# A new order of the opening: buffers filled first, the first sequence's keys split and bounced ahead of its queries, queries read in two halves of eight heads

## The chip, the cores and the metric

The kernel runs on the eight cores of one Trainium2 chip at once. No core talks to another: each computes the result of its own sequence, and repeats for all eight sequences the part of the first layer that decides how many tokens an expert has taken before. The metric is the device time of the slowest core in microseconds (us). The median of 3 runs of the kernel before is 352.73 us (352.0 to 352.75).

## The reference, cut to what matters

The input is `x` (8 sequences, 256 tokens, 128 features), a context of the same shape, and distances (8, 256, 256). Two layers follow each other:

```
x = x + L0_attn(layernorm(x))                     # gated recurrence along the tokens, 256 states
x = x + L0_xattn(layernorm(x), ctx, ctx, dist)    # 16 heads of 8, softmax(q k^T - log(dist) * |scale|)
x = x + L0_ffn(layernorm(x))                      # 8 experts, top 2, capacity counted over all sequences
x = x + L1_attn(layernorm(x))                     # gated linear attention
x = x + L1_xattn(layernorm(x), ctx, ctx)          # mLSTM with 4 heads
x = x + L1_ffn(layernorm(x))                      # 8 experts, top 2
```

The change is in the first sequence of the first two lines: the recurrence (`h = decay * h + input`, a scan), the keys and values from the context, the queries from the normalised result of the recurrence, and the scores of 16 heads.

## The kernel before, in words

Each core holds a list of eight sequences ("slots"), its own first. The work of a slot k is written as generators, one set per engine: `rnn(k)` (norm, three gate products of two halves each, tanh, scan, output product, sum into `x_in`), `proj(k)` (keys, values, norm, queries, and the cut of queries and keys into three bf16 parts), `attention()` (16 units per slot, each two heads of one half of the queries: scores, bias with the minimum taken along the row, exponential, transposes, copy, product with the values) and `outcome(k)`. Every yield carries a time in slots, and `together` always takes the generator whose time is smallest; this alone sets the order of instructions on each engine. `rnn_at` and `proj_at` give the times, `RNN_AHEAD` and `PROJ_AHEAD` shift the first slots. An engine runs its instructions strictly in this order and waits at semaphores.

The scores need a float32 product's precision from bf16 operands. So `q` and `k` of a slot, `qk_f` (128 features x 256 tokens, features ordered by position in the head), are cut into three bf16 parts, `qk_p`, by cast, difference, cast, difference. `bounce_qk(k)` on the SP queue writes the parts to DRAM (`bounce_q`, `bounce_k`), waits until they are there, and reads them back, six transfers of 24 rows and 16 heads, into `qr` and `kr` of 72 rows (nine pairs of parts by 8 features). `scores` of the first unit of a slot waits for all six. One tensor has its row blocks repeated in DRAM and is read in shifted windows; before, this is the queries (`bounce_q[s:s + PARTS]`).

`keep_clock(n)` issues n products of zeros on TensorE into a bank nobody reads; a float32 product of 256 columns shows as two matmul rows (passes) in the profile. `rnn_pack` holds the identity, the gate weights and the output weights of the recurrence, `att_pack` all weights of the attention. Distances of the eight slots are loaded into `nb`, ScalarE takes their logarithm in place (`log_dist`), GpSimd multiplies by the scale (`bias_ready`). In the profile `mix` is one scratch buffer with several uses, among them the gates, the scan's states, `qk_f` and the scores after the bias. The mixture of experts of the first layer is worked off in the later slots, and after the last slot come the second layer's parts.

## Time and profile before

| | |
|---|---|
| median of 3 runs | 352.73 us (352.0 to 352.75) |
| the profiled execution's own time | 351.78 us |
| its span (core 3, the longest of 347.8 to 350.0) | 350.0 us |
| mean granted TensorE clock of the cores | 0.951 to 0.961 |
| busy in the span | TensorE 90%, VectorE 68%, ScalarE 69%, GpSimd 20% |
| chain that ended last | TensorE 63%, VectorE 13%, ScalarE 9%, issue 7%, DMA 4% |

The busy shares are means over stages with different limits; in the first 44 us none of the engines works through. In the rows, a line starts with the time from the span's start and the time that the row covers, then engine, line of the program, operation, the tile written and the tiles read, and the count. In brackets stands how long the engine sat idle before, and who ended it. SPq is SP's queue, which only issues transfers; PEclk is the granted TensorE clock of a stretch, 1.00 for 2.4 GHz and 0.50 for 1.2 GHz.

### The profile page before, as it was taken

What the parts mean: (1) busy time and instruction counts of PE and PEld (TensorE: products, weight loads), DVE (VectorE), ACT (ScalarE), POOL (GpSimd) and SP (SyncE); (2) the same over time, 40 slices, a digit from 0 to 9 for tenths busy, and PEclk for the clock granted to TensorE, in tenths of its full rate; (3) what the DMA queues carried; (4) which work ended last, traced back from release to release, by engine and by line L of the source; (5) the groups of instructions that cost most, each with busy time, mean ns of one, the idle gap of its engine ahead of it and who ended that gap; (6) DMA issues with size and microseconds to landing.
All of it is one profiled execution on the core that took longest, in us unless ns stands there. A gap on an engine that the chain in (4) does not pass through costs nothing.

```text
span 350.0 us, 8391 instructions; the slowest of 8 cores (347.8 to 350.0 us)
## 1 busy us (share of the span) xinstructions
PE 316.4 (90%) x2823; PEld 255.3 (73%) x2823; DVE 238.1 (68%) x974; ACT 241.8 (69%) x559; POOL 69.6 (20%) x94
## 2 busy tenths in 40 slices
PE   5955498999999999999999999999988998898996
PEld 3643375787677877877877877788857786687996
DVE  4165568969989979988978987677638584454212
ACT  1583059999999899999989989987972214305451
POOL 4141232232350241213214113000000130120000
PEclk9698769999999999999999999999999999769999
DMA  6803705926717505705303404934040000000000
GB/s 168 286 1 90 164 3 147 276 79 158 191 51 159 142 12 131 188 21 129 70 1 104 96 1 114 239 90 120 0 122 3 0 0 2 0 0 2 2 2 15
DMA packets 26115, 29.57 MB, mean 84 GB/s; under 512 B 2764, under 2 KB 21460, under 8 KB 24792
## 3 DMA queue, kind: packets, MB, share of 16 engines
q1 hardware_dynamic: 26072, 29.03, 32.8%
q8 instruction: 23, 0.38, 0.5%
q14 instruction: 20, 0.16, 0.2%
HBM read 24.70 MB, written 4.33 MB: 83 GB/s over the span
## 4 chain that ended last, share of the span: by engine, by line
PE 63%; DVE 13%; ACT 9%; issue 7%; DMA 4%; POOL 1%; SPq 1%; DVEq 0%; ACTq 0%; POOLq 0%
PE bank L916 12%; PE bank L1001 8%; PE bank L938 8%; PE bank L836 6%; PE bank L897 5%; PE bank L810 5%; ACT prob L693 4%; PE bank L1185 4%; PE bank L1020 3%; DMA kr<-bounce_k 2%; PE bank L845 2%; PE bank L815 2%; DVE mix L1393 2%; DVE mix L1289 2%; DVE mix L1295 1%
## 5 line engine op out<-in xcount | busy, mean ns | idle before, releaser
L693 ACT ACTIVATE prob<-mix,mneg 128x256 f32<-128x256 f32 x256 | 120.4, 512 | 7.0 <-DVE mneg L1393 6.9
L1393 DVE CUSTOM_DVE_ANT_0 mix<-bank,nb 128x256 f32<-128x256 f32 x256 | 97.2, 418 | 20.4 <-PE bank L897 14.7
L916 PE MATMUL bank<-rnn_pack,prob 128*128 128x128 f32 x512 | 80.7, 280 | 0.1
L680 ACT COPY pT<-bank 128x512 f32<-128x512 f32 x112 | 65.2, 582 | 4.9 <-PE bank L916 4.4
L916 PEld LDWEIGHTS bank<-rnn_pack,prob 128*128 128x128 f32 x512 | 57.0, 141 | 14.7 <-issue 12.0
L897 PE MATMUL bank<-kr,qr 72*128 72x256 bf16 x256 | 49.6, 276 | 2.2 <-DMA kr<-bounce_k 2.0
L938 PE MATMUL bank<-pT,v_pad 128*32 128x128 f32 x1024 | 41.2, 278 | 3.1 <-ACT pT L680 3.0
L938 PEld LDWEIGHTS bank<-pT,v_pad 128*32 128x32 f32 x1024 | 24.3, 109 | 18.7 <-issue 10.6
L810 PE MATMUL bank<-idle_zeros 128*128 128x256 f32 x122 | 32.7, 424 | 2.2 <-POOL phalf L517 1.3
L836 PE MATMUL bank<-n_rnn_xnT,rnn_pack 128*128 128x256 f32 x96 | 31.5, 439 | 2.2 <-ACT mix L649 1.2
L897 PEld LDWEIGHTS bank<-kr,qr 72*128 72x128 bf16 x256 | 25.0, 100 | 8.9 <-DMA kr<-bounce_k 2.2
L1001 PE MATMUL bank<-w_down,hid 128*128 128x128 f32 x256 | 31.1, 275 | 0.0
L1001 PEld LDWEIGHTS bank<-w_down,hid 128*128 128x128 f32 x256 | 30.2, 192 | 0.4
L810 PEld LDWEIGHTS bank<-idle_zeros 128*128 128x128 f32 x122 | 25.8, 217 | 6.5 <-POOL phalf L517 1.3
L649 ACT ACTIVATE mix<-bank,b_rnn_half 128x256 f32<-128x256 f32 x48 | 21.0, 478 | 8.5 <-PE bank L836 8.1
L836 PEld LDWEIGHTS bank<-n_rnn_xnT,rnn_pack 128*128 128x128 f32 x96 | 18.3, 221 | 5.9 <-ACT mix L649 2.6
L792 ACT ACTIVATE hid<-bank,later_pack 128x256 f32<-128x256 f32 x32 | 13.1, 476 | 11.8 <-PE bank L1185 11.7
L1393 DVE DVE_READ_ACCUMULATOR2_ANT mneg<- 128x1 f32 x256 | 21.1, 83 | 0.0
L1675 DVE SCALAR_TENSOR_TENSOR x_e<-bank,gate,x_e 128x128 f32<-128x128 f32 x16 | 5.0, 347 | 20.1 <-PE bank L1001 20.1
L635 ACT COPY n_rnn_xnT<-bank 128x256 f32<-128x256 f32 x10 | 3.8, 380 | 20.1 <-PE bank L815 20.0
L563 POOL TENSOR_TENSOR mix<-mix,qk_p 128x512 f32<-128x512 f32 x7 | 8.1, 1161 | 47.5 <-DVE qk_p L1341 47.5
L845 PE MATMUL bank<-rnn_pack,mix 128*128 128x128 f32 x64 | 9.9, 303 | 8.1 <-DVE mix L1300 8.1
(254 smaller groups left out, 460.2 us busy)
## 6 DMA issues: line engine op xcount, KB each, us to landing
qr<-bounce_q SPq DMA_DIRECT2D x24, 192.0 KB
kr<-bounce_k SPq DMA_DIRECT2D x24, 192.0 KB
w_up<-in_w_up SPq DMA_DIRECT2D x8, 512.0 KB, 8.3
w_down<-in_w_down SPq DMA_DIRECT2D x8, 512.0 KB, 10.0
nb<-in_dist SPq DMA_DIRECT2D x8, 256.0 KB, 6.9
bounce_q<-qk_p SPq DMA_DIRECT2D x8, 192.0 KB, 2.4
bounce_k<-qk_p SPq DMA_DIRECT2D x8, 192.0 KB, 2.5
later_pack<-in_later_pack SPq DMA_DIRECT2D x1, 1028.5 KB
```

The source lines that it names most:

```text
L649: last = nc.scalar.activation(dst[:, e], gate_bank(k, g)[:, e * S:(e + 1) * S], ACT.Tanh, bias=b_rnn_half[:, g * EH + e:g * EH + e + 1], s ...
L680: nc.scalar.copy(pT[:, unit % PT_RING], bank[TURN + unit % 2][:]).then_inc(pT_act.sem, 1)
L693: last = nc.scalar.activation(prob[:, unit % PROB_RING, j], sc[:, unit % SC_RING, j], ACT.Exp, scale=-1.0, bias=mneg[:, k % 2, col:col + 1])
L810: nc.tensor.matmul(bank[idle][:, 0:S], idle_zeros[:, 0:P], idle_zeros[:], start=True, stop=True)
L836: last = nc.tensor.matmul(gate_bank(k, g)[:, half(e)], w_rnn[:, c * P:(c + 1) * P], n_rnn.xnT[:], start=True, stop=True)
L845: last = nc.tensor.matmul(bank[RNN][:, tok(n)], hT[:, e, tok(n)], wd_rnn[:, e], start=(e == 0), stop=(e == EH - 1))
L897: last = nc.tensor.matmul(bank[SCORE + unit % 2][:, half(j)], qr[:, k % 2, h, tok(qt)], kr[:, k % 2, h, :], start=True, stop=True)
L916: last = nc.tensor.transpose(bank[TURN + unit % 2][:, tok(NT * j + kt)], prob[:, unit % PROB_RING, j, tok(kt)], ident[:])
L938: last = nc.tensor.matmul(bank[VALUE][g * GROUP:(g + 1) * GROUP, to:to + P], window, pT[:, unit % PT_RING, tok(NT * j + kt)], start=first, ...
L1001: last = nc.tensor.matmul(to[:, tok(n)], hid[:, e % HID_RING, c, tok(n)], w_down[:, e, c], start=(c == 0), stop=(c == FC - 1))
L1185: last = nc.tensor.matmul(bank[2 * (e % 2) + c2][:, half(c)], w_up[:, e, f:f + P], n_moe.xnT[:], start=True, stop=True)
L1393: last = nc.vector.tensor_tensor_reduce(sc[:, unit % SC_RING, j], bank[SCORE + unit % 2][:, j * S:(j + 1) * S], nb[:, k, qt], 1.0, BIG, AL ...
```

## The change

The opening is no longer made of `rnn(0)` and `proj(0)`: each engine gets an `opening()` that holds the whole of slot 0 up to its scores, with times written in microseconds (`open_at`). `rnn(1)` is placed among it by a table of times, `SECOND_RNN`. `proj(1)` is placed 0.24 of a slot later than before and `rnn(0)`'s rest falls away. In detail:

- GpSimd fills all buffers first. TensorE issues 8 idle products ahead of the first transposes instead of 5, then 4, 10 and 3 at later places (before: 5 and 2).
- The loads are split: the recurrence's output weights leave `rnn_pack`, and what keys, values and queries need forms `row_pack`; distances are loaded in two groups of four, and their logarithms are taken in two groups.
- Keys of slot 0 are computed right behind the first gates and cut, written and read back (five blocks, in shifted windows) before the queries exist. Query parts are written one by one as they are cut, and read in two halves of eight heads; the first unit waits for keys and the first half, the fifth unit for the second half. From now on keys are the ones with repeated blocks in every slot.
- The gates of slot 1 use the two score banks and the first turn bank.

```diff
-RNN_AHEAD = (0.65, 0.10, -0.01)
-PROJ_AHEAD = (-0.05, -0.01, -0.08)
+RNN_AHEAD = (None, None, -0.01)
+PROJ_AHEAD = (None, -0.25, -0.08)
+OPENING_US, SLOT_US = 29.0, 27.0
+SECOND_RNN = {0.05: 7.6, 0.08: 7.7, 0.11: 7.8, 0.19: 10.5, 0.22: 9.7, 0.25: 11.3, 0.27: 11.8, 0.285: 12.2, 0.3: 8.9,
+      0.36: 17.0, 0.375: 17.4, 0.42: 12.7, 0.435: 13.1, 0.45: 17.9, 0.465: 18.3, 0.55: 15.4, 0.565: 15.8,
+      0.6: 19.2, 0.615: 19.6, 0.75: 22.2, 0.76: 22.7, 0.61: 23.2, 0.01: 23.9, 0.5: 24.6, 0.8: 25.7, 0.89: 26.9,
+      0.99: 17.95, 0.97: 18.9}
...
-RNN_PACK = (("ident", (P,)), ("b_rnn", (3 * EH,)), ("w_rnn", (3 * E0,)), ("wd_rnn", (E0 // P, D)))
-ATT_PACK = (("w_x", (4, D)), ("b_xqk", (2,)), ("center", (P,)), ("w_route", (2, NE)), ("wo_nat", (D,)), ("bo_col", (1,)),
+RNN_PACK = (("ident", (P,)), ("b_rnn", (3 * EH,)), ("w_rnn", (3 * E0,)))
+ROW_PACK = (("w_x", (4, D)), ("b_xqk", (2,)), ("bv_row", (D,)))
...
+def open_at(us):
+    return (us - OPENING_US) / SLOT_US
 def rnn_at(k, step):
+    if k == 1:
+        return open_at(SECOND_RNN[round(step, 3)])
...
+    def spread(dst, bounce, shift, slot, arrived, h0=0, h1=H):
+        for s in range(PARTS):
+            rows = slice(s * PARTS * HD, (s + 1) * PARTS * HD)
+            src = bounce[shift * s:shift * s + PARTS].rearrange("a (d h) t -> (a d) h t", h=H)
+            sp.dma_start(dst[rows, slot, h0:h1], src[:, h0:h1]).then_inc(arrived, 16)
+    def k_to_dram(arrived):
+        sp.dma_start(bounce_k[0:PARTS].rearrange("a p t -> p a t"), qk_p[:, 1]).then_inc(arrived, 16)
+        sp.dma_start(bounce_k[PARTS:].rearrange("a p t -> p a t"), qk_p[:, 1, 0:PARTS - 1]).then_inc(arrived, 16)
     def bounce_qk(k):
-        sp.wait_ge(parts_ready.sem, parts_ready.at(k, 1))
-        if k >= 1:
-            sp.wait_ge(qr_in.sem, qr_in.at(k - 1, qr_in.per))
-        sp.dma_start(bounce_q[0:PARTS].rearrange("a p t -> p a t"), qk_p[:, 0]).then_inc(bounced.sem, 16)
-        sp.dma_start(bounce_q[PARTS:].rearrange("a p t -> p a t"), qk_p[:, 0, 0:PARTS - 1]).then_inc(bounced.sem, 16)
-        sp.dma_start(bounce_k.rearrange("a p t -> p a t"), qk_p[:, 1]).then_inc(bounced.sem, 16)
-        sp.wait_ge(bounced.sem, bounced.at(k, 48))
+        sp.wait_ge(parts_ready.sem, k)
+        if k == 1:
+            sp.wait_ge(first_qr[0], 32 * PARTS)
+            sp.wait_ge(first_qr[1], 16 * PARTS)
+        else:
+            sp.wait_ge(qr_in.sem, qr_in.at(k - 2, qr_in.per))
+        sp.dma_start(bounce_q.rearrange("a p t -> p a t"), qk_p[:, 0]).then_inc(bounced.sem, 16)
+        k_to_dram(bounced.sem)
+        sp.wait_ge(bounced.sem, bounced.at(k - 1, 48))
         if k >= 2:
             sp.wait_ge(s_psum.sem, s_psum.at(k - 2, UNITS))
-        for s in range(PARTS):
-            block_rows = slice(s * PARTS * HD, (s + 1) * PARTS * HD)
-            for dst, src in ((qr, bounce_q[s:s + PARTS]), (kr, bounce_k)):
-                sp.dma_start(dst[block_rows, k % 2], src.rearrange("a (d h) t -> (a d) h t", h=H)).then_inc(qr_in.sem, 16)
+        spread(qr, bounce_q, 0, k % 2, qr_in.sem)
+        spread(kr, bounce_k, 1, k % 2, qr_in.sem)
...
     setup_load(sp, rnn_pack[:], a["rnn_pack"], rnn_weights_in)
     load_x(1)
-    for k in range(SLOTS):
-        sp.dma_start(nb[:, k], a["dist"][k]).then_inc(dist_loaded.sem, 16)
+    setup_load(sp, row_pack[:], a["row_pack"], row_in)
     load_ctx(0)
+    setup_load(sp, wd_rnn[:], a["wd_rnn"], rnn_out_in)
+    load_dist(0)
     setup_load(sp, att_pack[:], a["att_pack"], weights_in)
+    load_dist(1)
     load_ctx(1)
+    sp.wait_ge(k_cut, PARTS)
+    k_to_dram(k_out)
+    load_ctx(2)
+    sp.wait_ge(k_out, 32)
+    spread(kr, bounce_k, 1, 0, first_qr[0])
     load_x(2)
-    load_ctx(2)
-    bounce_qk(0)
+    for part in range(PARTS):
+        sp.wait_ge(q_cut, part + 1)
+        sp.dma_start(bounce_q[part], qk_p[:, 0, part]).then_inc(q_out, 16)
+    sp.wait_ge(q_out, 16 * PARTS)
+    for i in range(2):
+        spread(qr, bounce_q, 0, 0, first_qr[i], i * H // 2, (i + 1) * H // 2)
     load_x(3)
     load_ctx(3)
     bounce_qk(1)
...
+    def opening():
+        yield open_at(0)
+        set_buffers()
+        yield open_at(4.8)
...
+        inverse_root(0, 0)
+        yield open_at(9.3)
+        pool.wait_ge(rnn_tanh.sem, 1)
+        nc.gpsimd.tensor_scalar(decay_f, decay_f, 0.5, 0.5, ALU.mult, ALU.add).then_inc(rnn_decay.sem, 1)
+        yield open_at(10.2)
+        pool.wait_ge(rnn_tanh.sem, 2)
+        nc.gpsimd.tensor_scalar(gate_i, gate_i, 1.0, 1.0, ALU.add, ALU.mult).then_inc(rnn_input.sem, 1)
+        yield open_at(16.5)
+        inverse_root(1, 0)
+        yield open_at(18.3)
+        pool.wait_ge(xn_ready[1].sem, 1)
+        pool.wait_ge(x_rnn.sem, 1)
+        pool.wait_ge(att_setup, 3)
+        nc.gpsimd.tensor_tensor(x_att[:], x_in[:, 0], bo_row[:].unsqueeze(1).to_broadcast([P, NT, D]), ALU.add
+                                ).then_inc(x_kept.sem, 1)
+        yield open_at(22.2)
+        pool.wait_ge(q_cut, PARTS)
+        pool.wait_ge(log_dist.sem, 1)
+        nc.gpsimd.tensor_scalar(nb[:, 0], nb[:, 0], dscale_abs[:, 0:1], None, ALU.mult).then_inc(bias_ready.sem, 1)
...
+    def opening():
+        yield open_at(6.9)
+        turn_out(0, bank[RNN], 0)
+        act.wait_ge(rnn_prepared, 1)
+        for g in range(3):
+            for e in range(EH):
+                gate_tanh(0, g, e)
+        yield open_at(11.0)
+        act.wait_ge(kv_psum.sem, 1)
+        act.wait_ge(row_in, 16 * ROW_LOADS)
+        nc.scalar.activation(qk_f[:, 1], bank[PROJ][:, 0:S], ACT.Identity, bias=b_xqk[:, 1:2]).then_inc(qk_sb.sem, 1)
+        yield open_at(12.0)
+        take_logs(0)
+        yield open_at(18.8)
+        turn_out(1, bank[PROJ], 0)
+        yield open_at(20.0)
+        act.wait_ge(q_psum.sem, 1)
+        act.wait_ge(att_setup, 1)
+        nc.scalar.activation(qk_f[:, 0], bank[PROJ][:, S:2 * S], ACT.Identity, bias=bq_scaled[:, 0:1],
+                             scale=-HD ** -0.5).then_inc(qk_sb.sem, 1)
+        yield open_at(20.5)
+        take_logs(1)
...
-    keep_clock(5, VALUE)
+    keep_clock(8, VALUE)
...
+    def opening():
+        yield open_at(6.4)
+        turn(0, bank[RNN], 0)
+        yield open_at(7.3)
+        pe.wait_ge(xnT_ready[0].sem, 1)
+        for g in range(3):
+            if g == 2:
+                pe.wait_ge(rnn_prepared, 2)
+            for e in range(EH):
+                gate_product(0, g, e)
+        yield open_at(10.0)
+        pe.wait_ge(row_in, 16 * ROW_LOADS)
+        keys(0)
+        values(0)
+        yield open_at(14.0)
+        pe.wait_ge(rnn_out_in, 16 * OUT_LOADS)
+        pe.wait_ge(rnn_prepared, PREPARED)
+        rnn_output(0)
+        yield open_at(15.9)
+        pe.wait_ge(weights_in, 16 * LOADS)
...
+        keep_clock(4, VALUE)
+        yield open_at(18.4)
+        pe.wait_ge(v_ready.sem, 1)
+        turn(1, bank[PROJ], 0)
+        yield open_at(19.3)
+        pe.wait_ge(xnT_ready[1].sem, 1)
+        nc.tensor.matmul(bank[PROJ][:, S:2 * S], w_x[:, 0], n_att.xnT[:], start=True, stop=True).then_inc(q_psum.sem, 1)
+        yield open_at(20.2)
...
+        pe.wait_ge(att_setup, 3)
...
+        keep_clock(10, VALUE)
+        yield open_at(24.9)
...
+        yield open_at(27.5)
+        keep_clock(3, VALUE)
...
+        if k == 1:
+            pe.wait_ge(rnn_tanh.sem, rnn_tanh.at(0, 1))
...
+            if unit == 0:
+                pe.wait_ge(first_qr[0], 32 * PARTS)
+            elif unit == H // 4:
+                pe.wait_ge(first_qr[1], 16 * PARTS)
+            elif u == 0:
+                pe.wait_ge(qr_in.sem, qr_in.at(k - 1, qr_in.per))
             if unit >= 2:
...
+    def opening():
+        x = x_in[:, 0]
+        yield open_at(3.6)
+        dve.wait_ge(x_loaded[0].sem, 16)
+        layer_norm(0, x, 0)
+        normalised(0, x, 0)
         dve.wait_ge(rnn_weights_in, 16 * RNN_LOADS)
         nc.vector.tensor_scalar(b_rnn_half[:], b_rnn[:], 0.5, None, ALU.mult).then_inc(rnn_prepared, 1)
         nc.vector.tensor_scalar(w_rnn[:, 2 * E0:], w_rnn[:, 2 * E0:], 2.0, None, ALU.mult).then_inc(rnn_prepared, 1)
         nc.vector.tensor_scalar(b_rnn_twice[:], b_rnn[:, 2 * EH:], 2.0, None, ALU.mult).then_inc(rnn_prepared, 1)
+        yield open_at(10.4)
+        dve.wait_ge(rnn_out_in, 16 * OUT_LOADS)
         nc.vector.tensor_scalar(wd_rnn[:], wd_rnn[:], 0.25, None, ALU.mult).then_inc(rnn_prepared, 1)
+        dve.wait_ge(row_in, 16 * ROW_LOADS)
+        nc.vector.tensor_scalar(bq_scaled[:], b_xqk[:, 0:1], -HD ** -0.5, None, ALU.mult).then_inc(att_setup, 1)
+        yield open_at(11.0)
+        dve.wait_ge(rnn_prepared, PREPARED)
+        dve.wait_ge(rnn_tanh.sem, 3)
+        for e in range(EH):
+            best_candidate(0, e)
+        dve.wait_ge(rnn_cand.sem, 1)
+        dve.wait_ge(rnn_input.sem, 1)
+        done = mark(nc.vector.scalar_tensor_tensor(gate_i, cand, 1.0, gate_i, ALU.add, ALU.mult))
+        after(done)
+        dve.wait_ge(rnn_decay.sem, 1)
+        for e in range(EH):
+            nc.vector.tensor_tensor_scan(hT[:, e], decay_f[:, e], gate_i[:, e], 2.0, ALU.mult, ALU.add).then_inc(rnn_state.sem, 1)
+        yield open_at(13.9)
+        dve.wait_ge(qk_sb.sem, 1)
+        nc.vector.tensor_copy(qk_p[:, 1, 0], qk_f[:, 1]).then_inc(k_cut, 1)
+        dve.wait_ge(buffers_set, BUFFERS)
+        nc.vector.tensor_tensor(v_pad[:, 0, :, 1:, 0:HD], bank[PROJ][:, S:2 * S].rearrange("p (n h d) -> p n h d", n=NT, h=H),
+                                bv_row[:].rearrange("p (h d) -> p h d", h=H).unsqueeze(1).to_broadcast([P, NT, H, HD]),
+                                ALU.add).then_inc(v_ready.sem, 1)
+        dve.wait_ge(k_cut, 1)
+        link(nc.vector.tensor_tensor(qk_f[:, 1], qk_f[:, 1], qk_p[:, 1, 0], ALU.subtract))
+        nc.vector.tensor_copy(qk_p[:, 1, 1], qk_f[:, 1]).then_inc(k_cut, 1)
+        yield open_at(15.9)
+        dve.wait_ge(rnn_y.sem, 1)
+        nc.vector.tensor_tensor(x, tiles(bank[RNN][:, 0:S]), x, ALU.add).then_inc(x_rnn.sem, 1)
+        dve.wait_ge(x_rnn.sem, 1)
+        layer_norm(1, x, 0)
+        dve.wait_ge(k_cut, 2)
+        nc.vector.tensor_tensor(qk_p[:, 1, 2], qk_f[:, 1], qk_p[:, 1, 1], ALU.subtract).then_inc(k_cut, 1)
+        yield open_at(17.6)
+        normalised(1, x, 0)
+        yield open_at(18.8)
+        dve.wait_ge(weights_in, 16 * LOADS)
...
+        yield open_at(20.4)
+        dve.wait_ge(qk_sb.sem, 2)
+        nc.vector.tensor_copy(qk_p[:, 0, 0], qk_f[:, 0]).then_inc(q_cut, 1)
+        dve.wait_ge(q_cut, 1)
+        link(nc.vector.tensor_tensor(qk_f[:, 0], qk_f[:, 0], qk_p[:, 0, 0], ALU.subtract))
+        nc.vector.tensor_copy(qk_p[:, 0, 1], qk_f[:, 0]).then_inc(q_cut, 1)
+        dve.wait_ge(q_cut, 2)
+        nc.vector.tensor_tensor(qk_p[:, 0, 2], qk_f[:, 0], qk_p[:, 0, 1], ALU.subtract).then_inc(q_cut, 1)
+        yield open_at(22.3)
...
+        yield open_at(26.0)
...
```

On the SP queue, at the place behind the loads of the packs. `bounce_q` and `bounce_k` are the DRAM buffers, `qr` and `kr` what the scores read. Before:

```order
L450 DMA ctxT_f<-in_ctxT 128x256
L445 DMA x_in<-in_x 128x256
L450 DMA ctxT_f<-in_ctxT 128x256
L457 DMA bounce_q<-qk_p 128x3x256
L458 DMA bounce_q<-qk_p 128x2x256
L459 DMA bounce_k<-qk_p 128x3x256
L466 DMA qr<-bounce_q 24x4096
L466 DMA kr<-bounce_k 24x4096
```

And after the change:

```order
L476 DMA ctxT_f<-in_ctxT 128x256
L486 DMA bounce_k<-qk_p 128x3x256
L487 DMA bounce_k<-qk_p 128x2x256
L476 DMA ctxT_f<-in_ctxT 128x256
L483 DMA kr<-bounce_k 24x4096 x3
L471 DMA x_in<-in_x 128x256
L533 DMA bounce_q<-qk_p 128x256 x3
L483 DMA qr<-bounce_q 24x2048 x6
```

The keys' way through DRAM now stands whole in front of the queries', with the load of the third sequence's x between them.

On VectorE, at the end of the opening, where the second sequence's recurrence is finished. L1300, and L1502 after the change, is the scan; `n_rnn_stats` belongs to the norm of the next sequence. Before:

```order
L1289 SCALAR_TENSOR_TENSOR mix<-bank,b_rnn_twice,mix 128x256 x2
L1295 SCALAR_TENSOR_TENSOR mix<-mix 128x512
L1300 SCALAR_TENSOR_TENSOR mix<-mix 128x256 x2
L1303 TENSOR_TENSOR x_in<-bank,x_in 128x256
L1254 BN_STATS n_att_stats<-x_in 128x6 x2
L1260 BN_AGGR n_att_mv<-n_att_stats 128x2 x2
L1264 TENSOR_SCALAR n_att_ve<-n_att_mv 128x2
L1254 BN_STATS n_rnn_stats<-x_in 128x6 x2
```

And after the change:

```order
L1497 SCALAR_TENSOR_TENSOR mix<-mix 128x512
L1385 BN_STATS n_rnn_stats<-x_in 128x6 x2
L1502 SCALAR_TENSOR_TENSOR mix<-mix 128x256 x2
L1391 BN_AGGR n_rnn_mv<-n_rnn_stats 128x2 x2
L1395 TENSOR_SCALAR n_rnn_ve<-n_rnn_mv 128x2
L1478 TENSOR_TENSOR spot_wowr<-att_pack,bank2 128x12x8
L1478 TENSOR_TENSOR spot_wowr<-att_pack,bank2 128x4x8
L1482 COPY spot_wowr<-att_pack 128x16
L1505 TENSOR_TENSOR x_in<-bank0,x_in 128x256
L1385 BN_STATS n_att_stats<-x_in 128x6 x2
```

The statistics of the third sequence's x, which wait for its load, moved in front of the second sequence's scans.

On VectorE in the first sequence's attention, at the cast that begins the cut of the second sequence's queries and keys (`qk_p<-mix`). An ISA row with `mix,mneg` is the bias of one head; bank3 holds the scores of the even units, bank4 of the odd ones. Before, from the second unit (the rows ahead of these are the first unit's):

```order
L1393 ISA mix,mneg<-bank4,nb 128x256
L1393 ISA mneg 128x1
L1336 SCALAR_TENSOR_TENSOR logit_x<-bank1,n_att_std,bowr 128x8 x2
L1341 CAST qk_p<-mix 128x2x256
L1393 ISA mix,mneg<-bank3,nb 128x256
```

And after the change, from behind the fifth unit's bias:

```order
L1544 COPY pT<-bank6 128x512
L1561 ISA mix,mneg<-bank4,nb 128x256
L1561 ISA mneg 128x1
L1561 ISA mix,mneg<-bank4,nb 128x256
L1561 ISA mneg 128x1
L1525 SCALAR_TENSOR_TENSOR logit_x<-bank1,n_att_std,bowr 128x8 x2
L1534 CAST qk_p<-mix 128x2x256
L1561 ISA mix,mneg<-bank3,nb 128x256
```

The cast stood behind the second unit's bias and now stands behind the sixth's, that is behind four more units and two copies of transposed probabilities.

## Rows read from the trace of the kernel before

**Rows 1.** Chain of waits in order of time: start, us, what.
```profile
31.86 2.27 DMA bounce_k<-qk_p
36.36 7.53 DMA kr<-bounce_k
```

**Rows 2.** Timeline of the opening, TensorE and ScalarE.
```profile
1.26 4.20 PE L810 MATMUL bank<-idle_zeros 128*128 128x256 f32 x10 [1.26 <-POOL phalf L517]
...
8.48 0.66 PE L815 MATMUL bank<-rnn_pack,n_rnn_xn 128*128 128x128 f32 x2 [3.03 <-DVE n_rnn_xn L1244]
...
23.72 0.44 PE L815 MATMUL bank<-rnn_pack,n_rnn_xn 128*128 128x128 f32 x2 [1.47 <-DVE n_rnn_xn L1244]
...
24.62 0.70 PE L836 MATMUL bank<-n_rnn_xnT,rnn_pack 128*128 128x256 f32 x2 [0.46 <-ACT n_rnn_xnT L635]
...
30.42 1.13 PE L836 MATMUL bank<-n_rnn_xnT,rnn_pack 128*128 128x256 f32 x4 [0.58 <-ACT mix L649]
...
31.59 0.84 ACT L649 ACTIVATE mix<-bank,b_rnn_half 128x256 f32<-128x256 f32 x2 [1.22 <-PE bank L836]
```

**Rows 3.** DMA issues: tiles, count, KB each, median us from issue to landing.
```profile
rnn_pack<-in_rnn_pack SPq DMA_DIRECT2D x1, 579.0 KB, 6.7
```

**Rows 4.** Timeline of the opening, VectorE.
```profile
16.09 0.88 DVE L1289 SCALAR_TENSOR_TENSOR mix<-bank,b_rnn_twice,mix 128x256 f32<-128x256 f32 x2 [7.21 <-ACT mix L649]
...
17.73 1.27 DVE L1300 TENSOR_TENSOR_SCAN mix<-mix 128x256 f32<-128x256 f32 x2
...
20.32 0.42 DVE L1303 TENSOR_TENSOR x_in<-bank,x_in 128x256 f32<-128x256 f32 x1 [1.31 <-PE bank L845]
...
28.54 0.43 DVE L1341 CAST qk_p<-mix 128x512 bf16<-128x512 f32 x1 [3.00 <-ACT mix L672]
...
30.18 0.69 DVE L1351 TENSOR_TENSOR qk_p<-mix,qk_p 128x512 bf16<-128x512 f32 x1
...
38.08 0.42 DVE L1303 TENSOR_TENSOR x_in<-bank,x_in 128x256 f32<-128x256 f32 x1 [2.23 <-PE bank L845]
...
40.53 0.59 DVE L1244 TENSOR_SCALAR n_att_xn<-x_in,n_att_mv,n_att_rstd 128x128 f32<-128x128 f32 x2
```

**Rows 5.** Timeline of the opening, ScalarE: the eight logarithms.
```profile
17.28 5.01 ACT L657 ACTIVATE nb<-nb,tiny 128x512 f32<-128x512 f32 x8
```

**Rows 6.** Timeline of the SP queue: issues only.
```profile
34.15 0.38 SPq L466 DMA_DIRECT2D qr<-bounce_q  x1
...
55.78 0.32 SPq L466 DMA_DIRECT2D qr<-bounce_q  x1
...
58.45 0.41 SPq L470 DMA_DIRECT2D w_up<-in_w_up  x1
```

**Rows 7.** Stretches: PE, PEld, DVE, ACT, POOL busy, PEclk, DMA share, GB/s.
```profile
32.00:33.00 1.00, 0.00 (x0) 0.00 (x0) 0.50 (x4) 0.43 (x2) 0.00 (x0) 1.00 1.00 286
45.00:50.00 5.00, 5.00 (x22) 3.89 (x20) 2.86 (x16) 3.16 (x8) 1.16 (x1) 0.57 0.00 0
60.00:65.00 5.00, 5.00 (x64) 4.03 (x65) 4.40 (x24) 4.45 (x11) 0.00 (x0) 1.00 0.97 180
65.00:68.00 3.00, 3.00 (x37) 2.50 (x36) 2.90 (x19) 3.00 (x8) 2.09 (x3) 1.00 1.13 317
68.71:96.00 27.29, 25.97 (x286) 20.25 (x286) 22.95 (x106) 25.51 (x62) 7.92 (x9) 1.00 0.61 155
```

**Rows 8.** Timeline of the first sequence's attention: VectorE, TensorE, ScalarE.
```profile
44.73 0.42 DVE L1393 CUSTOM_DVE_ANT_0 mix<-bank,nb 128x256 f32<-128x256 f32 x1 [2.32 <-issue]
...
47.93 0.42 DVE L1341 CAST qk_p<-mix 128x512 bf16<-128x512 f32 x1
...
53.34 0.42 DVE L1393 CUSTOM_DVE_ANT_0 mix<-bank,nb 128x256 f32<-128x256 f32 x1
...
67.36 0.38 PE L897 MATMUL bank<-kr,qr 72*128 72x256 bf16 x2
...
70.11 0.55 ACT L693 ACTIVATE prob<-mix,mneg 128x256 f32<-128x256 f32 x1
```

300 lines of the change are left out of this document (145 added, 155 removed).

## Prediction

> **What bounds the kernel now.** I read the table of cores first: core 3 has the longest span, 350.0 us, and the profiled execution took 351.78 us, so 1.8 us lie outside the span; the median of the runs is 352.73, 0.95 above it. Then the chain of waits in order of time. Up to 44 us it is one thin chain of small operations and transfers, not a busy engine: gate products, the write of the three-part keys and queries to DRAM, and 7.53 us behind the last issue that reads them back into `kr` and `qr` [rows 1]. Only then do the first scores run. From there the table by stretches shows 27.29 us for the second sequence, with TensorE busy 25.97 and ScalarE 25.51 [rows 7], and the sequences behind it run the same order of work. So they follow each other at a pitch that the opening does not touch, and the end follows the last of them. Whatever time the first bias operation comes earlier, the kernel gains, unless the first sequence or the step to the second one takes longer. I therefore build the opening of the new kernel up to that first bias operation (now at 44.73 [rows 8]), then correct the first sequence and the first step.
>
> **Up to the gates.** Eight idle products replace five. Five logical ones are ten passes in 4.20 us from 1.26 [rows 2]; sixteen passes end at 7.98. `rnn_pack` shrinks from 579 to 451 KB; it landed 6.7 us after its issue at 1.24 [rows 3], that is 7.94, and 128 KB less, at rates between 180 and 317 GB/s [rows 7], is 0.4 to 0.7 less, about 7.3. The idle products are thus the later of the two. GpSimd's fills now stand ahead of the normalisation instead of beside it; whatever the normalisation gains by that hides behind 7.98, and I book nothing. Transposes and copy take 0.90 at full clock (23.72 to 24.62 [rows 2]): products start at 8.9, the first tanh 1.17 later (30.42 to 31.59 [rows 2]) at 10.05. I expect a high clock there, since TensorE no longer idles the 3.03 us ahead of 8.48 [rows 2]; ScalarE is then the bound: three pairs at 0.86 end at 12.6, and VectorE's next step, at 16.09 now [rows 4], starts at 12.7.
>
> **Up to the queries.** From the last tanh to the sum into `x_in` the vector chain takes 4.23 (16.09 to 20.32 [rows 4]), so the sum starts at 16.95; the first cut of K, the values and the second cut, some 1.2 us by the widths of [rows 4], fit into the 1.3 us in which TensorE makes the output. From the sum to the end of the normalised x it is 3.04 (38.08 to 41.12 [rows 4]): 20.0. Turn and copy are 0.85, 20.85. ScalarE then has two tanh of the second sequence in front, 0.86, and the query copy, 0.48: 22.2. Its first four logarithms are done at about 19 (two table loads of some 1.2, as between VectorE's start at 16.09 [rows 4] and the first logarithm at 17.28, and half of 5.01 [rows 5], from about 13.6), in time for the tanh that follow, and the later four, about 5.3 us behind the query copy, end at 28. The cuts took 2.33 for 512 columns (28.54 to 30.87 [rows 4]); 256 columns are about 1.25: queries cut at 23.5. Keys: their last cut follows the norm statistics, 18.85.
>
> **The two bounces.** Keys: two writes, the last issued at 19.35, plus 2.27 from last issue to landing [rows 1]: 21.65. Reads: six of them took from 34.15 to 43.89 [rows 1, 6]; with 0.85 of head that is 1.48 each, so the three for K end at 26.95. Behind them SP issues x of the third sequence, then the query parts at 23.3, 23.75 and 24.2. If these writes passed the K reads they would land at 26.5. I take it that they queue: the loads issued right behind the second sequence's reads, at 58.45 [rows 6], show up in the DMA table only when the rate rises from 180 to 317 GB/s at 65 us [rows 7]. Then 320 KB at the 286 GB/s of today's writes [rows 7] follow 26.95: 28.1. By the Trainium skill (page "DMA: Bandwidth & Descriptors", section "Queues, rings and completion order") each DMA engine takes up its descriptors in the order of its ring, which speaks against putting the keys first; the rate rows agree with it. In that order the query parts land at 28.1 and my sum stands; out of it, at 26.5, it would be 1.6 us better. Query reads of eight heads are 0.85 + 3 x 0.74 = 3.1: first scores at 31.2.
>
> **What then stands ahead of the first bias operation.** VectorE now reads the statistics of the third x in front of the second sequence's scans (first pair of order rows). That x lands behind the K reads, at about 27.5; statistics 0.48, scans 1.27, output products 1.32 up to the sum [rows 4]: 30.6; then sum, statistics, x of the third sequence and aggregation, 0.42 + 0.56 + 0.60 + 0.25 (the first and third from [rows 4], the others from the 3.04 above): 32.4. The scores end at about 32.0, so VectorE is late by 0.4. First bias operation at 32.4 against 44.73: **-12.3**. If the writes pass the reads it is about 1.6 earlier; if reads and landings are a quarter slower, some 2 later.
>
> **The first sequence.** Today it starts at half clock (mean 0.57 from 45 to 50 us [rows 7]) and reaches the end of the sixth unit's bias at 53.76, 9.03 after the start [rows 8]. The new kernel adds there three idle products, keys and values of the second sequence (TensorE 1.3 + 0.9 at full clock, twice that at half) and 0.8 of ScalarE. If the clock is high, ScalarE's work bounds the stretch, 1.1 less than today; if it has fallen (TensorE waits some 2.5 us for the scans; behind a wait of 3.03 us the two transposes at 8.48 took 0.66, those at 23.72 took 0.44 [rows 2]), 2.5 more. I take 0, between them, for the ten idle products end at 27.
>
> **The step to the second sequence.** Its first cast is moved from behind the second unit to behind the sixth (second pair of order rows). Today: cast at 47.93, reads issued at 55.78, 7.85 later [rows 6, 8], landed 9.74 later at 65.5, and TensorE asks for them at 67.36 [rows 8]: 1.84 to spare. The cast now follows unit six: in today's trace 54.1, 6.15 later. So the reads land 4.3 us after TensorE asks. ScalarE wants these scores' exponentials only at 70.11 [rows 8], with scores and bias of 1.14 before it, so 1.6 of it is absorbed: **+2.7**. Bounds: 0, if VectorE and ScalarE reach the cast sooner relative to the units, and 4.3 if nothing is absorbed, since turns of earlier units stand behind the waiting scores on TensorE.
>
> **Sum.** -12.3 + 0 + 2.7 = -9.6, from 351.78 to 342.2 in the profiled execution; against the median, 352.73 - 9.6 = 343.1 us. Splits of packs and of the distance loads add four issues on SP of 0.4 to 0.7 us; what they feed is wanted later than it lands (all eight distances are in by 17.28 today [rows 5], and ScalarE asks for the first four at about 14.9), so nothing is booked; uncovered, it would be at most the 2.4 between these two. Later sequences keep their order, and their bounces keep bytes and count.
>
> **Rivals.**
> 1. No stall and a high clock: the step costs 0 and the first sequence runs 1.1 faster: -13.4, 339.3. For it: ten more idle products, and an x load that may land sooner. Against: the reads of `qr` and `kr` alone take longer than the cast leaves them.
> 2. The query writes overtake the K reads, -1.6 more than my sum: 341.5. Against it stand the rates of [rows 7].
> 3. Clock down and nothing absorbed: -12.3 + 2.5 + 4.3 = -5.5, 347.2. For it: the waits that are left in front of the first scores. Against: the part of the wait that ScalarE's backlog covers in [rows 8].
> 4. Slower than before: the bounce itself becomes slower in its new form (queries' reads all ahead of keys', five blocks of K in DRAM instead of five of Q). Place: the reads in front of every sequence. Today's is 3.7 + 9.74; from the third sequence on 3.5 us are to spare and 1.2 can be absorbed. A bounce longer by d adds d once and d - 4.7 six times; the gain of 9.6 is used up from d = 5.4. With d = 6 it is -9.6 + 6 + 7.8 = +4.2, 357. Nothing but the new order speaks for it; bytes, row sizes and count are the same.
> 5. The change does not do what it says, because the first scores wait for something else: ScalarE's later logarithms end at 28.0, GpSimd's bias product at about 26. Either would have to slip by more than 4 us to be felt, and by 14 to undo the gain: 352.7.
>
> **Chances and range.** My sum 45% (own range 341.3 to 345.2), rival 1 22%, rival 2 10%, rival 3 18%, rival 4 3%, rival 5 2%. The range 338.3 to 347.5 leaves out the outer part of rivals 1 and 3 and all of 4 and 5. A measurement of this kernel can tell about 0.2%, 0.7 us, from no change. Faster 95%, within it 1%, slower 4%.
>
> **What would show it.** In the new trace: gate products at about 8.9 at a clock near 1.0; last tanh of the first sequence near 12.6; reads of `kr` issued near 21.7, first read of `qr` near 28; first score product near 31 and first bias operation near 32.4, behind statistics and not behind TensorE. Then a wait of TensorE for a DMA of `kr` at the seventeenth unit, of 2 to 4 us, and pitches of 27.3 after it. I would be wrong if the query writes land at 26.5, if the first sequence shows a clock other than mixed, or if no wait stands before the second sequence.

## The result, and the profile after

The changed kernel takes **360.89 us** (median of 5 runs; before, on the same chip, 352.29): a ratio of **1.0235, interval 1.0218 to 1.0252**, slower by 8.6 us. Forecast were 343.1 us and faster. Its profiled execution took 360.64 us with a span of 358.9 on core 4, 8.9 more than the 350.0 of before.

The table of cores and TensorE's rows of the page already name the place. The second figure is the mean granted clock, 0.95 to 0.96 on every core before.

```profile
core 3: 355.4 us, clock 0.898
core 4: 358.9 us, clock 0.892
...
PE   8995979999999999999999999999988998898996
...
PEclk9886786888888888888999999999999999869999
```

A slice of the page is 9 us. From the second slice to the nineteenth the clock row stands at 8, with dips. The stretches of core 4 give the edges and the price; the first four rows are sequences one, two, three and six. A row gives the stretch, its length, then busy time and (x) count of TensorE, its weight loads, VectorE, ScalarE and GpSimd, then the granted clock, the share of the DMA engines and GB/s.

```profile
33.81:64.76 30.95, 27.58 (x211) 21.39 (x210) 20.61 (x96) 21.34 (x51) 8.49 (x10) 0.74 0.40 96
64.76:93.95 29.19, 29.17 (x284) 23.20 (x282) 22.56 (x104) 25.60 (x61) 7.91 (x9) 0.81 0.59 157
93.95:125.17 31.22, 31.22 (x292) 24.93 (x293) 25.54 (x116) 25.80 (x61) 7.17 (x8) 0.81 0.41 104
185.95:213.24 27.29, 27.04 (x295) 21.60 (x294) 22.53 (x97) 25.47 (x61) 6.62 (x8) 1.00 0.27 65
...
10.00:12.00 2.00, 2.00 (x13) 1.82 (x12) 0.00 (x0) 1.98 (x6) 1.24 (x2) 1.00 1.01 215
...
13.00:14.00 1.00, 1.00 (x4) 0.88 (x5) 0.93 (x3) 1.00 (x1) 0.00 (x0) 0.81 0.96 331
...
170.00:172.00 2.00, 2.00 (x26) 1.54 (x26) 1.53 (x6) 1.71 (x5) 0.00 (x0) 0.81 0.64 188
...
174.00:176.00 2.00, 2.00 (x27) 1.67 (x18) 1.99 (x7) 1.50 (x5) 0.00 (x0) 1.00 0.76 156
```

Between 12 and 14 us the granted clock goes from 1.00 to 0.81, on all eight cores, and it is back at 1.00 between 172 and 174 us. 0.81 is neither of the two levels of 1.2 and 2.4 GHz (0.50 and 1.00), and [rows 7] show nothing like it: the second sequence of before ran at 1.00 in 27.29 us with TensorE busy for 25.97. At 0.81 TensorE is busy for all but 0.02 of 29.19, and is the bound. Once the clock is back, the pitch is 27.29 as ever.

The sum of the two traces, from the first bias operation of each sequence: it comes at 33.81 instead of 44.73 [rows 8], **-10.9**. The seven steps from there to the last sequence were 23.98, 26.69, 27.05, 27.30, 27.30, 27.30, 24.49 and are 30.95, 29.19, 31.22, 31.41, 29.37, 27.29, 24.47: **+7.0, +2.5, +4.2, +4.1, +2.1, 0, 0**. Together, the first bias operation included, +8.9, as much as the span grew. Nothing behind 174 us plays a part.

The opening is close to the one that was forecast. Start, us, engine, what, on core 4:

```profile
1.26 6.40 PE L901 MATMUL bank<-idle_zeros 128*128 128x256 f32 x16 [1.26 <-POOL phalf L570]
...
8.34 2.86 PE L915 MATMUL bank<-n_rnn_xnT,rnn_pack 128*128 128x256 f32 x12 [0.46 <-ACT n_rnn_xnT L701]
...
9.57 2.50 ACT L709 ACTIVATE mix<-bank,b_rnn_half 128x256 f32<-128x256 f32 x6 [1.29 <-PE bank L915]
...
21.76 1.14 SPq L483 DMA_DIRECT2D kr<-bounce_k  x3
...
28.56 2.34 SPq L483 DMA_DIRECT2D qr<-bounce_q  x6
...
27.61 0.49 DVE L1385 BATCH_NORM_STATS2 n_rnn_stats<-x_in 128x6 f32<-128x128 f32 x2 [1.99 <-DMA x_in<-in_x]
...
33.81 0.42 DVE L1561 CUSTOM_DVE_ANT_0 mix<-bank,nb 128x256 f32<-128x256 f32 x1 [1.35 <-issue]
...
29.42 1.32 PE L924 MATMUL bank<-wd_rnn,mix 128*128 128x128 f32 x8 [1.34 <-DVE mix L1502]
33.02 1.03 PE L1028 MATMUL bank<-kr,qr 72*128 72x256 bf16 x4 [2.28 <-DMA qr<-bounce_q]
33.85 2.76 PE L901 MATMUL bank<-idle_zeros 128*128 128x256 f32 x6
36.41 0.63 PE L906 MATMUL bank<-rnn_pack,n_rnn_xn 128*128 128x128 f32 x2
```

Twelve gate passes take 2.86 us, 0.24 each, all at full clock, and end at 11.2. The clock falls 1 to 3 us later. And the last but one row shows the three idle products of the opening's end behind the first scores: six passes in 2.76 us, 0.46 each, while VectorE waits for the next scores. The wait for `kr` that was forecast ahead of the second sequence is not there: behind the first scores no core of this trace waits for a read of `kr`.

### The profile page after: what moved, and what is told of

The parts are those of the page before. It is cut to its first block, busy times and chain, and to the rows that moved or that the text cites. A ratio compares the mean times of both kernels' runs of the same rounds, so it can differ in the third digit from the quotient of the medians.

```text
span 358.9 us, 8459 instructions; the slowest of 8 cores (355.4 to 358.9 us)
## 1 busy us (share of the span) xinstructions
PE 337.4 (94%) x2849; PEld 274.0 (76%) x2849; DVE 236.1 (66%) x978; ACT 246.6 (69%) x562; POOL 69.5 (19%) x94
## 4 chain that ended last, share of the span: by engine, by line
PE 79%; ACT 6%; DVE 6%; issue 3%; DMA 2%; POOL 2%; SPq 0%; DVEq 0%; ACTq 0%; POOLq 0%
PE bank L1047 17%; PE bank L1069 10%; PE bank L1132 8%; PE bank L1028 7%; PE bank L901 7%; PE bank L915 6%; PE bank L1316 4%; PE bank L1151 4%; PE bank L924 2%; ACT prob L784 2%; PE bank L1102 2%; PE bank L906 2%; ACT pT L771 1%; DMA bounce_q<-qk_p 1%; PE bank L929 1%
## 5 line engine op out<-in xcount | busy, mean ns | idle before, releaser
L1561 DVE CUSTOM_DVE_ANT_0 mix<-bank,nb 128x256 f32<-128x256 f32 x256 | 97.7, 418 | 30.9 <-PE bank L1028 24.1
L1047 PE MATMUL bank<-rnn_pack,prob 128*128 128x128 f32 x512 | 87.4, 297 | 0.1
L1047 PEld LDWEIGHTS bank<-rnn_pack,prob 128*128 128x128 f32 x512 | 62.0, 149 | 16.5 <-issue 12.2
L1028 PE MATMUL bank<-kr,qr 72*128 72x256 bf16 x256 | 53.2, 294 | 2.4 <-DMA qr<-bounce_q 2.3
L1069 PE MATMUL bank<-pT,v_pad 128*32 128x128 f32 x1024 | 44.6, 296 | 2.5 <-ACT pT L771 2.3
L901 PE MATMUL bank<-idle_zeros 128*128 128x256 f32 x148 | 42.0, 444 | 2.3 <-POOL phalf L570 1.3
L1069 PEld LDWEIGHTS bank<-pT,v_pad 128*32 128x32 f32 x1024 | 26.1, 114 | 20.0 <-issue 12.4
L901 PEld LDWEIGHTS bank<-idle_zeros 128*128 128x128 f32 x148 | 32.5, 226 | 7.9 <-POOL phalf L570 1.3
L1028 PEld LDWEIGHTS bank<-kr,qr 72*128 72x128 bf16 x256 | 26.7, 105 | 9.7 <-issue 2.6
L1132 PEld LDWEIGHTS bank<-w_down,hid 128*128 128x128 f32 x256 | 30.9, 196 | 0.4
L915 PE MATMUL bank<-n_rnn_xnT,rnn_pack 128*128 128x256 f32 x96 | 30.0, 425 | 1.1 <-ACT n_rnn_xnT L701 1.1
L1544 DVE COPY pT<-bank 128x512 f32<-128x512 f32 x16 | 11.1, 691 | 12.5 <-PE bank L1047 12.5
```

Of the source, the lines that this page charges most:

```text
L901: nc.tensor.matmul(bank[idle][:, 0:S], idle_zeros[:, 0:P], idle_zeros[:], start=True, stop=True)
L915: ins = nc.tensor.matmul(gate_bank(k, g)[:, half(e)], w_rnn[:, c * P:(c + 1) * P], n_rnn.xnT[:], start=True, stop=True)
L1028: last = nc.tensor.matmul(bank[SCORE + unit % 2][:, half(j)], qr[:, k % 2, h, tok(qt)], kr[:, k % 2, h, :], start=True, stop=True)
L1047: last = nc.tensor.transpose(bank[TURN + unit % 2][:, tok(NT * j + kt)], prob[:, unit % PROB_RING, j, tok(kt)], ident[:])
L1069: last = nc.tensor.matmul(bank[VALUE][g * GROUP:(g + 1) * GROUP, to:to + P], window, pT[:, unit % PT_RING, tok(NT * j + kt)], start=first, ...
L1132: last = nc.tensor.matmul(to[:, tok(n)], hid[:, e % HID_RING, c, tok(n)], w_down[:, e, c], start=(c == 0), stop=(c == FC - 1))
```

## Experiments

Three questions: what lowers the clock, why the first sequence is longer even where the clock stays, and whether the two are one cost. In this kernel not every core falls in every execution, so for versions at the edge the spans of single cores are given beside the median. Ratios are against the kernel before on the same chip.

### What lowers the clock

Theory A: the first gate products, run hot (at full clock, 0.24 us a pass) on the cores at the same time. Rivals: more work in the window (B), or the stalls of the new order (C).

**a_idle0**, the opening's eight idle products removed:

```
-            keep_clock(8, VALUE)
```

> The new kernel without the eight idle products ahead of the first transposes. Theory A (the granted clock falls to 0.81 on all cores at about 13.5 us, because all eight cores now run their first gate products at full clock, and stays there until about 172 us): the gates run at half clock (0.50 from some 8 to 12 us), the opening ends 2 to 3 us later, no stretch at 0.81 follows, and the time is 343 to 348 us. Theory B (0.81 comes from the amount of work in the opening, whatever the clock of the first gates): 0.81 appears all the same, a few us later, and the time is 360 to 364. Theory C (the time is lost by the wait for the second sequence's reads, the clock is only a by-product): 360 whatever the clock.

349.49 us, ratio 0.9871 (0.9783 to 0.996). In its profiled execution no core falls to 0.81: means of 0.970 to 0.975, spans of 345.1 to 347.0. The gates are slower, as they should be: twelve passes in 4.45 us from 8.56 on core 4. The clock row reads 1.00 there all the same (8 to 12 us), so the 0.50 that was expected does not show in it; the durations of the passes do. So removing work worth nothing takes 11 us off, and a gain is there under the loss. The median of the four holds one execution of 352.86 us, in which cores 0 to 3 took 351 us at a mean clock of 0.953; the other three have a median of 348.74, and the ratio is that of these three.

**b_idle8**, the other side: the kernel before, with eight idle products in place of five.

```
-            keep_clock(5, VALUE)
+            keep_clock(8, VALUE)
```

> The kernel before with eight idle products at the start instead of five; nothing else is changed. They end near 7.7 us, so that the gate products at about 9.6 run at full clock instead of half. Theory A: the granted clock falls to 0.81 on all cores between 13 and 20 us, stays for some 160 us, and the time rises to 362 to 368. Theory B, C or a cause in the new order of work: the clock stays at 1.0 behind the gates and the time is 349 to 352, up to 3 us less than before.

363.88 us, ratio 1.0281 (1.0216 to 1.0347). The table of cores of its profiled execution:

```profile
core 1: 350.8 us, clock 0.956
core 2: 361.0 us, clock 0.889
core 3: 361.3 us, clock 0.889
...
core 6: 344.9 us, clock 0.965
```

Cores 2 to 5 fell at about 13 us and came back at 172 to 174; cores 0, 1, 6 and 7 ran the same program beside them and did not. Three idle products alone make the old order as slow as the changed kernel. The gates are hot on all eight cores here, 2.86 us each, and four fell: hot gates do not bring every core down. Theory C falls, as neither the order nor the stalls are new here, and B fell with a_idle0, where the same work apart from the idle products, at a colder clock, brought no core down in the profiled execution.

**a_idle5**, the changed kernel with five in place of eight:

> The new kernel with five idle products at the start instead of eight. They end near 5.5 us and the transposes can start near 6.2, so TensorE has hardly idled and the gates should still run at full clock. Theory A: 0.81 as in the new kernel, time 359 to 361. If the three idle products themselves are the cause: no 0.81, 342 to 346. Theory B: as theory A.

It sits on the edge: 347.99, 360.06, 362.75 and 351.24 us. In the second of these, cores 0 and 1 had spans of 358 at a clock of 0.89, the others 342 to 346 at 0.97; in the third it was cores 0, 1, 6 and 7. The median says nothing here, the two groups do. The expectation that the gates still run at full clock held on half of the cores: in the profiled execution, the first of the four, the twelve passes took 2.86 us on cores 0, 3, 4 and 7, one of each pair of neighbours, and 4.43 to 5.49 us on the others, and no core fell. So hot gates on four cores are not always enough. How many cores must run them at once no run tests by itself.

**a_late0**, the eight kept and the later 4, 10 and 3 removed:

> The new kernel without the idle products at the three later places (4, 10 and 3), with the eight at the start. Theory A: 0.81 starts at about 13.5 us as in the new kernel, ahead of all of them; time 358 to 363. If the idle products of the opening as a whole hold the low clock: it ends much earlier than 172 us, and the time is below 352.

359.56 us, ratio 1.0172 (1.0087 to 1.0257), 0.81 as before from 12 to 172 us. The later idle products are not the cause.

Then, what about the gates? **t_zero**: everything as in the changed kernel, but the first sequence's gate products take zeros as moving operand, so that its recurrence is not the reference's.

```
-  ... w_rnn[:, c * P:(c + 1) * P], n_rnn.xnT[:], ...
+  ... w_rnn[:, c * P:(c + 1) * P], idle_zeros[:] if k == 0 else n_rnn.xnT[:], ...
```

> The changed kernel with all idle products; the gate products of the first sequence take zeros as moving operand in place of the normalised x, so that part of the result is left out. Passes, waits and times are the same. Theory D (the granted 0.81 comes from what the hot products switch on all cores at once, so data matters): no 0.81, or on fewer cores, untripped about 346 to 348. Rival T (only the time at full clock matters, whatever the data): 0.81 on all cores from 13 to 172 us as before, about 360.

347.32 us (347.17 to 347.55), ratio 0.984 (0.9813 to 0.9868). TensorE does as many passes between 8 and 12 us as in the changed kernel, at 1.00, and no core falls:

```profile
PEclk9998798999999999999999999999999999769999
```

Same instructions, same times, other data, 13.6 us apart. What the gates feed changes too, but the next product that takes it, the output product, starts at 14.4 us or later in the changed kernel, behind the fall. The data of the gate products decide, so it is not the time at full clock as such.

**t_quiet**: does the DMA traffic, 310 GB/s or so per core at that time, share in it? The sync engine waits for the last tanh before it loads the distances.

```
+            sp.wait_ge(rnn_tanh.sem, 3)
             load_dist(0)
```

> The changed kernel with all its idle products; the sync engine waits for the last tanh of the first sequence (about 12.5 us) before it issues the distance loads, so that the hot gate products run while the DMA queues move little. Theory M (the traffic of some 310 GB/s per core at 8 to 14 us helps to trip the granted 0.81): no 0.81 or on fewer cores, about 350, with the distances a few us later. Theory P (the gate products alone trip it): 0.81 on all or most cores from 13 to 172 us, 360 or more.

364.51 us (363.13 to 391.43, 4 runs, without an interval). In the profiled execution core 0 fell at 14 us, with its queues silent while the gate products ran:

```profile
8.00:10.00 2.00, 1.54 (x8) 1.34 (x8) 0.87 (x4) 0.63 (x2) 0.32 (x1) 1.00 0.01 4
10.00:12.00 2.00, 2.00 (x13) 1.79 (x12) 0.00 (x0) 1.98 (x6) 1.16 (x2) 1.00 0.00 0
...
core 0: 363.6 us, clock 0.889
...
core 3: 347.1 us, clock 0.970
```

Traffic is not needed. But two to six cores fell in each of the four executions, where in four of five of the changed kernel all eight did, so that it adds something is not excluded. One of the four executions took 391.43 us, with a mean clock of 0.80 on cores 0 to 3 and 0.89 on 6 and 7; what the former was stays open.

By the Trainium skill (page "TensorE: Matmul & The Clock Gate", section "Part 1: The HAM clock gate (the "warmup" mystery)", boxed note on the peak-current limiter) a die goes to 13/16 of its clock, 0.81, once three of its cores run dense products, and zero data never do that. The level agrees with the traces, and so do the zeros, here as moving operand alone. That it would take the whole die and last as long as the load does not: cores 2 and 3 fell without 0 and 1, and the attention of all eight cores runs at 1.00, untouched in a_idle0 and behind 174 us in the changed kernel. There the measurement decides.

### Why the first sequence is longer

With the clock out of the way the first sequence still takes some 29.5 us instead of 24.0. Its trace in a_idle0 (core 4) shows a row of waits:

```profile
46.84 1.17 POOL L629 TENSOR_TENSOR mix<-mix,qk_p 128x512 f32<-128x512 f32 x1 [9.99 <-DVE qk_p L1533]
...
49.70 1.57 POOL L635 TENSOR_SCALAR nb<-nb,dscale_abs 128x512 f32<-128x512 f32 x1
51.23 0.62 POOL L616 TENSOR_SCALAR mix<-mix 128x512 f32<-128x512 f32 x1
51.82 0.62 POOL L619 TENSOR_SCALAR mix<-mix 128x512 f32<-128x512 f32 x1
...
52.56 0.69 DVE L1496 SCALAR_TENSOR_TENSOR mix<-mix 128x512 f32<-128x512 f32 x1 [2.36 <-POOL mix L619]
...
44.80 0.60 PE L1046 MATMUL bank<-rnn_pack,prob 128*128 128x128 f32 x4
...
54.71 1.13 PE L923 MATMUL bank<-wd_rnn,mix 128*128 128x128 f32 x8 [3.08 <-DVE mix L1501]
...
56.86 1.12 PE L1046 MATMUL bank<-rnn_pack,prob 128*128 128x128 f32 x4
```

GpSimd works in order. Its two subtractions (the first at 46.84) wait for the second sequence's cast (L1533), which is late now; behind them stand the bias product and then the gate operations of the third sequence (L616, L619). VectorE waits for these, and TensorE for VectorE's scans: 3.07 to 3.08 us on every core, where it waited 0.69 to 0.70 in the kernel before. After 3.08 us of idleness TensorE's next four transposes take 1.12 us, where they took 0.60 ahead of it.

**b_cast25** puts only that shift into the kernel before:

```
-PROJ_AHEAD = (-0.05, -0.01, -0.08)
+PROJ_AHEAD = (-0.05, -0.25, -0.08)
```

> The kernel before with the planner's shift of the second sequence's projection changed from -0.01 to -0.25, nothing else: its keys, values, query product and cast move behind four to six units, GpSimd's gate operations of the third sequence behind the later subtractions. Theory (this shift alone costs the first sequence what the changed kernel shows there, apart from its idle products): keys and values no longer run in the opening, the cast is some 5 us later, a wait of 2 to 3 us for GpSimd's gates appears: 2 to 4 us more, about 355.5. Rival (all of it absorbed, and keys and values leave the path ahead of the first scores): 351 to 352.5.

357.13 us, ratio 1.0121 (1.0088 to 1.0154): +4.4 by a single number, somewhat more than expected. The number moves keys and values of the second sequence as well, from the opening into the first sequence, so the 4.4 is the price of the whole shift and not of the cast alone. The same waits appear (core 3):

```profile
57.50 1.57 POOL L569 TENSOR_SCALAR nb<-nb,dscale_abs 128x512 f32<-128x512 f32 x1
...
59.62 0.62 POOL L545 TENSOR_SCALAR mix<-mix 128x512 f32<-128x512 f32 x1
...
62.50 1.84 PE L845 MATMUL bank<-rnn_pack,mix 128*128 128x128 f32 x7 [3.06 <-DVE mix L1300]
```

**d_pool**, on top of a_idle0: only GpSimd's bias product moved behind the two gate operations.

```
-                yield proj_at(k, 0.63)
+                yield proj_at(k, 0.63 if k > 1 else 0.93)
```

> The changed kernel without the eight idle products at the start, and GpSimd's bias product of the second sequence (1.57 us) moved behind its two gate operations of the third sequence. In the trace without this edit VectorE stands 2.36 us and TensorE 3.08 us until GpSimd has done both subtractions of the key and query parts, the bias product and then the two gate operations (49.7 to 52.4 us). Theory (the cast moved behind the sixth unit blocks GpSimd's queue, and that stall is part of the 5.9 us that the first sequence grew by): TensorE's wait shrinks from 3.08 to about 1.5, the first sequence is 1.57 shorter, about 348.0 against 349.5 without the edit. Rival (the stall is covered by work that is late anyway, so its length does not matter): 349.5, the same.

351.77 us, ratio 0.9963 (0.9927 to 1.0). A miss. TensorE's wait for the scans did shrink, to 1.91 to 1.93, but the kernel won nothing: on all eight cores the next sequence then waits for its keys, 2.00 to 3.76 us, where no core of a_idle0 does. On core 4, the slowest:

```profile
66.84 0.61 PE L1027 MATMUL bank<-kr,qr 72*128 72x256 bf16 x2 [3.15 <-DMA kr<-bounce_k]
```

That is the stall which I had forecast for the changed kernel. It lay behind the sooner one and showed where that was eased, so a shorter wait at one place came back at the next. Why the time is even some 3 us above the 348.74 of a_idle0 is not settled by it.

**d_no3**, on top of a_idle0: without the three idle products behind the first scores.

> The changed kernel without the eight idle products at the start and without the last three (six passes, 2.76 us, which run right behind the first two units' score products). Theory (these three stand on the path: VectorE waits 3.70 us for the third unit's scores behind them): 2.7 us sooner, less what the clock loses, about 347 against 349.5 with them. Rival (they keep the clock high, and without them the products behind run at half speed): keys, values, gate products of the next 4 us cost 2 us more, net about 349.

348.48 us, ratio 0.989 (0.9838 to 0.9942), against 0.9871 of a_idle0: no difference. What they cost stands in the trace of a_idle0 (core 4), where VectorE waits for the third unit's scores behind them:

```profile
34.58 2.76 PE L901 MATMUL bank<-idle_zeros 128*128 128x256 f32 x6
39.78 0.42 DVE L1560 CUSTOM_DVE_ANT_0 mix<-bank,nb 128x256 f32<-128x256 f32 x1 [3.70 <-PE bank L1027]
```

Without them that wait is 1.46 us, but more of the products behind then run at half clock (four gate passes in 1.91 us, where they took 1.03), so removed they bring little.

The profiled execution of d_no3 shows one thing more. Cores 4 and 5 fell to 0.81 at some 317 us and stayed there to the end, though the gates of this version are not hot:

```profile
PEclk9998796999999999999999999999999999698888
...
core 3: 343.4 us, clock 0.969
core 4: 350.1 us, clock 0.953
```

So the hot gates of the start are one way to 0.81 and not the only one; what brought it on here no run shows. A mean of 0.953 is also what cores 0 to 3 had in the one long execution of a_idle0, which left no trace.

That left two edits to try, each for its own: the cast brought forward, and the three idle products put where TensorE waits anyway.

**e_cast**, on top of a_idle0: the second sequence's projection compressed in the planner (the times that `proj_at` gives), so that its cast stands behind three units in place of six in the trace.

```
-            return k - 1.33 + step - (PROJ_AHEAD[k] ...)
+            return -0.08 + 0.5 * step if k == 1 else k - 1.33 + step - (PROJ_AHEAD[k] ...)
```

> The changed kernel without the eight idle products at the start, and the second sequence's projection compressed in the planner (-0.08 + 0.5 x step in place of -0.08 + step), so that its first steps keep their place and the cast stands behind four units in place of eight, with GpSimd's gate operations of the third sequence no longer held up. Theory (the late cast makes the first sequence longer, as its shift alone made the kernel before 4.4 us slower): TensorE's wait of 3.08 us for the scans goes, the first sequence falls from some 29.5 to 26.5 us, about 346.5 against 349.5 without this edit. Rival (the first sequence is long for its added work at the front, keys, values and idle products): 349 or more.

346.93 us, ratio 0.9838 (0.9808 to 0.9867). TensorE's wait for the scans is gone (core 4):

```profile
55.42 1.13 PE L923 MATMUL bank<-wd_rnn,mix 128*128 128x128 f32 x8 [0.76 <-DVE mix L1501]
```

But the first sequence went from 29.5 to 28.6 us only, where 26.5 was expected, and against a_idle0 (348.74, or 0.9871) the gain is 1 to 2 us, which lies within the intervals. **e_best**, the same without the three idle products:

> As the run with the compressed projection, and also without the last three idle products, which stand behind the first two units' scores. Theory (both the late cast and these products are on the path): 1 to 2 us below the run with the compressed projection alone, about 345. Rival (the clock at which the next products run costs what the idle products took): the same as that run.

347.77 us, ratio 0.9858 (0.9826 to 0.989). The rival holds: no gain. **f_pre**, on top of a_idle0 and with the late cast: the three ahead of the first scores.

```
-                yield open_at(27.5)
+                yield open_at(25.9)
                 keep_clock(3, VALUE)
```

> The changed kernel without the eight idle products at the start, and with the last three idle products ahead of the first scores in place of behind the first two units; the late cast stays. Theory (two causes that add up): 3 us below the 349.5 that it gave without the second edit, 346.5, and 3 us above the 343.6 of both edits; VectorE's wait of 3.7 us for the third unit is gone, TensorE's wait of 3 us for the scans is still there. Rival (the late cast hides behind the idle products and the gain needs both): 348 or more.

346.72 us, ratio 0.984 (0.9826 to 0.9854): against a_idle0 again 1 to 2 us, the first sequence 27.8 instead of 29.5. The wait for the scans is still there on core 4, and the output products behind it take 2.04 us where they took 1.13 in a_idle0:

```profile
52.13 2.04 PE L923 MATMUL bank<-wd_rnn,mix 128*128 128x128 f32 x8 [3.08 <-DVE mix L1501]
```

**e_pre**, both edits:

> As the run with the compressed projection, with the last three idle products ahead of the first scores, in TensorE's wait for the query reads, in place of behind the first two units. Theory: they cost nothing there, as TensorE waits 1.1 to 2.3 us at that place, and warm the clock for the products behind: 1 to 3 us below the run with the compressed projection, about 344.5. Rival (the wait is shorter than their 2.5 us, and the scores come later): the same as that run or 1 us worse.

343.62 us, ratio **0.9742 (0.971 to 0.9775)**: 3.3 us below e_cast and 3.1 below f_pre, and its interval lies below both of theirs. So each edit brings 3 us once the other is made, and 1 to 2 by itself: the theory of f_pre, two causes that add up, holds only in part, and why they help each other is not settled. The idle products stand in the wait now, and what follows the scores runs at full clock (core 5):

```profile
32.44 1.46 PE L901 MATMUL bank<-idle_zeros 128*128 128x256 f32 x6
35.53 0.61 PE L1027 MATMUL bank<-kr,qr 72*128 72x256 bf16 x4 [1.63 <-DMA qr<-bounce_q]
35.98 0.60 PE L928 MATMUL bank<-ctxT_f,row_pack 128*128 128x256 f32 x2
36.41 0.38 PE L906 MATMUL bank<-rnn_pack,n_rnn_xn 128*128 128x128 f32 x2
```

**e_pre5** is the same kernel once more, in five rounds:

> The version without the eight idle products at the start, with the compressed projection of the second sequence and the last three idle products ahead of the first scores, again. 343.6 as in its first run, ratio 0.974 plus or minus 0.003, first sequence about 25 us, no 0.81 on any core. The rival is that its first run happened to have all cores early: 346.

343.7 us, ratio 0.9782 (0.9743 to 0.9821), a little above the 0.971 to 0.977 that was expected: four of the six runs took 342.98 to 343.78, and in two, of 347.09 and 347.33, one core needed 345 us at a mean clock of 0.970. No core's mean shows a long stretch at 0.81. This version beats both kernels.

**f_hot**: both edits, and the eight idle products at the start back.

> Both edits of the first sequence, and all eight idle products at the start. Theory (the granted 0.81 costs its own 13 us whatever else is mended): 0.81 on at least one pair of cores from about 13 to 172 us, 0.6 us or more earlier first scores, about 355 to 357, slower than the kernel before. Rival (part of what the lower clock cost was time lost in the first sequence): 350 or less.

358.39 us as the median of nine (357.2 to 363.04), all nine above every run of before (352.02 to 353.22 on that chip); cores 0 to 3 fell in each of them, others in some. The median is 1.4 above the expected range, the rival of 350 or less falls. The profiled execution:

```profile
core 0: 355.5 us, clock 0.898
...
core 3: 355.4 us, clock 0.898
core 4: 340.6 us, clock 0.980
...
core 7: 339.8 us, clock 0.985
```

Some 15 us between cores that run the same program. The lower clock costs its own, whatever the first sequence does.

Medians over the eight cores of each profiled execution, from the starts of the bias operations (us):

| version | first bias | first sequence | second | median time |
|---|---|---|---|---|
| before | 43.8 | 24.0 | 26.7 | 352.3 |
| changed | 33.0 | 30.9 | 29.2 | 360.9 |
| a_idle0 | 35.4 | 29.5 | 26.7 | 349.5 |
| t_zero | 33.7 | 28.9 | 26.7 | 347.3 |
| b_cast25 | 44.0 | 28.7 | 26.7 | 357.1 |
| e_cast | 35.3 | 28.6 | 26.7 | 346.9 |
| f_pre | 33.4 | 27.8 | 26.7 | 346.7 |
| e_pre | 34.1 | 24.8 | 26.7 | 343.6 |

The 349.5 of a_idle0 holds its one long execution, 348.7 is the median without it. t_zero is the changed kernel without its lower clock: -10.1 + 4.9 = -5.2, against a measured -5.4. The clock adds 13.6 (360.9 against 347.3, from two chips whose kernels before differ by 0.4). e_pre: -9.7 + 0.8 = -8.9, against -9.2.

## Why the prediction was wrong

**The step that failed** is the sentence that the sequences "follow each other at a pitch that the opening does not touch". I booked a high clock at the gates as a gain of the opening and nothing else. Hot gates with real data on all cores brought the clock to 0.81 for 160 us, where TensorE, at 25.97 of 27.29 us [rows 7], had no room for it. That term is +13.6 (changed kernel against t_zero), my sum had no place for it, and no rival named it: rival 3 lets the clock fall, but to the lower of its two levels and for the first sequence alone. The slower rival laid the price on the bounce, and behind the first scores no core of the changed kernel waits for a read of `kr` or `qr`.

**The first bias operation**, forecast at 32.4, came at 33.81: -10.9 instead of -12.3. Gates at 8.34 (8.9), key reads issued at 21.76 (21.7), statistics of the third x at 27.61 behind a load (27.5), query reads issued at 28.56 (28.1): the chain held within 0.6 us until there. Mis-sized is the last DMA term: from the first issue to the first scores 4.46 us, forecast 3.1 (its 0.85 us of head came from no row). So the scores, and not VectorE's statistics, came last: VectorE was ready at 32.46, as forecast, and stood idle for 1.35.

**The first sequence**, forecast at 0, measured +4.9 with the step to the second included (t_zero), where my terms gave +2.7. The +2.7 was a wait for `kr`, and no core of the changed kernel, of t_zero or of a_idle0 has it. That the reads of `kr` come late was right as arithmetic (d_pool shows the wait, 2.00 to 3.76 us), but TensorE asks for them later too, since the late cast first stops another queue: GpSimd's gate operations of the third sequence stand behind the subtractions that wait for the cast, and TensorE waits 3.1 us for the scans behind them instead of 0.7. I looked at VectorE's order and at the SP queue, not at GpSimd's. With the idle products out of the way, the late cast costs 3.1 us (f_pre against e_pre); in the old order the whole shift cost 4.4.

The other part are the three idle products behind the first scores, 3.3 us once the cast is early (e_cast against e_pre). I had counted them into that stretch, but without a term of their own: their six passes (2.76 us) vanished between the two bounds of -1.1 and +2.5, and I did not weigh that they stand ahead of the scores that VectorE waits for next. The two parts do not simply add up: from a_idle0, each edit alone brought 1 to 2 us, both together some 5.

**Rival 1** (no stall and a high clock, 339.3) is not reached by any version; with both stalls gone, e_pre stands at 343.6. **Rival 2** falls: the query reads were issued behind the key reads and the x load, at 28.56. **Rival 5** falls, the change does what it says. Of what I named as signs, the gates near 8.9 at a clock near 1.0, the last tanh (ended at 12.07, forecast 12.6) and the reads at 21.7 and 28 appeared. The first scores near 31, the statistics as the last thing ahead of the first bias, the wait for `kr` and the pitch of 27.3 behind it did not. That e_pre ends at the forecast time does not bear the forecast out, since it is another kernel.

## What to carry to other kernels

Idle products that warm TensorE are not free even where nobody waits for them: try them at several counts, read the clock of every core for the whole span, and time them with real data, since zeros hide what they trigger. Place them inside a wait that you see in the trace, never behind the instruction that the next engine is waiting for. When two stalls lie behind each other, easing one can show the next and bring nothing. And when an operation is moved later, go through the queue of every engine that waits for it, and ask what stands behind that wait.

## What the runs showed of the hardware

- A granted clock of 0.81 that starts at 12 to 14 us and ends at 172 to 174, in the trace of every version that fell at the start (changed kernel, a_late0, b_idle8, t_quiet, f_hot), though the work behind it is the same as ahead of it. Why it ends there no run shows.
- It can come at another place and without hot gates: in d_no3 on cores 4 and 5 from some 317 us to the end, 350.1 and 349.6 us against 341.9 to 345.0 on the other cores.
- Twelve gate passes in 2.86 us on all eight cores brought down four of them in b_idle8 and in t_quiet, and on four cores, one of each pair, none in the profiled execution of a_idle5.
- It takes cores in pairs: of (0,1), (2,3), (4,5) and (6,7) both fell or neither did, in each of the 30 executions in which a core's mean clock came to about 0.90 or less, and one pair of a die without the other (a_idle5, b_idle8, t_quiet).
- Zeros as moving operand of twelve passes kept all eight cores at 1.00 (t_zero), with 272 to 332 GB/s of traffic beside them; real data brought down cores with 4 GB/s (t_quiet).
- The granted clock reads 1.00 from 8 to 12 us in a_idle0 (core 4), while twelve gate passes take 4.45 us there, against 2.86 when hot.
- Behind a wait of 3.08 us, four transposes take 1.12 us instead of 0.60 (a_idle0), so a stall of TensorE costs more than its length.
